# A third decay buffer, in SBUF, for the chunked scan of a state-space and expert layer

## The diff under test

A third decay buffer `dA_sbuf` is added in SBUF; the two others stay in PSUM. Chunk `q` uses buffer `q % 3`, so chunks 2, 5, ... 125 (42 of 128) use the new one. ScalarE writes the decays of chunk `q+2` after scan `q-1`. The tokens of the experts `xg` are put in the same SBUF tensor as the rows `fg` gathered later, where the scratch of the routing lies already. VectorE clears the first column of the new buffer's four states once, at the start.

```diff
+R_DECAY = 3
...
-        xg = sb("xg", [P, 2, HID])
...
-        fg = sb("fg", [P, TB, HID])
+        xg = fg = sb("fg", [P, TB, HID])
+        dA_sbuf = sb("dA_sbuf", [P, CW])
...
-        dA = [pb(f"dA{s}", [P, CW]) for s in range(2)]
+        dA = [pb(f"dA{s}", [P, CW]) for s in range(R_DECAY - 1)] + [dA_sbuf]
...
                 if q < 2:
-                    act.wait_ge(cleared, q + 1)
+                    act.wait_ge(cleared, q + 2)
...
-                if q >= 2:
-                    act.wait_ge(scan_done, q - 1)
+                if q >= R_DECAY:
+                    act.wait_ge(scan_done, q - R_DECAY + 1)
...
-                    last = nc.scalar.activation(dA[q % 2][...
+                    last = nc.scalar.activation(dA[q % R_DECAY][...
...
-                    if q + 1 < CHUNKS:
-                        exps(q + 1)
-                        if q == 0:
-                            skip(0)
-                        if (q + 1) % CH == 0:
-                            skip((q + 1) // CH)
+                    if q == 0:
+                        exps(1)
+                        skip(0)
+                    if q + 2 < CHUNKS:
+                        exps(q + 2)
+                    if q + 1 < CHUNKS and (q + 1) % CH == 0:
+                        skip((q + 1) // CH)
...
+            clear(R_DECAY - 1)
...
-                nc.vector.tensor_tensor_scan(st[:, q % R_STATE, :], dA[q % 2][:, :], st[:, q % R_STATE, :], 0.0,
+                nc.vector.tensor_tensor_scan(st[:, q % R_STATE, :], dA[q % R_DECAY][:, :], st[:, q % R_STATE, :], 0.0,
                                              ALU.mult, ALU.add).then_inc(scan_done, 1)
```

More of the change, by code:

```diff
@@ L609, in exps @@
                     act.wait_ge(delta_done, i // 2 + 1)
-                if q >= 2:
-                    act.wait_ge(scan_done, q - 1)
+                if q >= R_DECAY:
+                    act.wait_ge(scan_done, q - R_DECAY + 1)
                 for n in range(NC):
                     at = V_A + NC * c + n
-                    last = nc.scalar.activation(dA[q % 2][:, n * STEPS + 1:(n + 1) * STEPS], dl[:, i % R_DELTA, 1:STEPS],
+                    last = nc.scalar.activation(dA[q % R_DECAY][:, n * STEPS + 1:(n + 1) * STEPS], dl[:, i % R_DELTA, 1:STEPS],
                                                 ACT.Exp, scale=ch[:, j, at:at + 1])
```

## The computation

```python
proj = xn @ W_in.T
u, gate = jnp.split(proj, 2, axis=-1)
u = silu(causal_conv(u) + conv_b)                # 4 taps for each channel
dt, Bm, Cm = jnp.split(u @ Wx.T, [R, R + N], axis=-1)    # R = 32, N = 16
dt, Bm, Cm = rmsnorm(dt), rmsnorm(Bm), rmsnorm(Cm)
delta = softplus(dt @ Wdt.T + dt_bias)

def step(state, xs):
    d_t, B_t, C_t, u_t = xs
    dA = jnp.exp(d_t[..., None] * A)
    state = dA * state + (d_t * u_t)[..., None] * B_t[:, None, :]
    return state, jnp.einsum('bdn,bn->bd', state, C_t)

s = ((ys + u * D_param) * silu(gate)) @ W_out.T
selected = jnp.argmax(softmax(xn @ gate_w.T + gate_b), axis=-1)
ffn = xn @ expert_w[selected].T + expert_b[selected]
```

## Where the time went without the edit

| | before |
|---|---|
| median of three runs, us | 563.17 |
| profiled execution, us | 561.98 |
| its span, us | 560.2 |
| TensorE busy | 456.3 us (81%) |
| VectorE busy | 487.7 us (87%) |
| ScalarE busy | 361.9 us (65%) |
| GpSimd busy | 440.6 us (79%) |

### Profiler output for the unedited kernel

One profiled execution on the slowest core, in us unless ns is written; L12 is line 12 of the kernel. 1 busy time (PEld: TensorE's weight loads), 2 busy tenths in 40 slices (PEclk: granted clock), 3 DMA queues, 4 the chain that ended last, 5 costly groups with the idle time before them and its releaser, 6 DMA issues. The chain is left out here.

```text
span 560.2 us, 7029 instructions
## 1 busy us (share of the span) xinstructions
PE 456.3 (81%) x2192; PEld 334.6 (60%) x2192; DVE 487.7 (87%) x465; ACT 361.9 (65%) x798; POOL 440.6 (79%) x229
## 2 busy tenths in 40 slices
PE   6989998799848899989787689889685666687885
PEld 5767556556535567565557667757565554574752
DVE  4779899899958889999899899996889996899982
ACT  2472748677945656678857949575957765785530
POOL 2035639999856469899959999998679999999991
PEclk9976998999959999999997789899988795878989
DMA  8538302665306972346018400030015222000011
GB/s 286 221 116 343 126 23 90 228 235 215 132 2 197 394 259 108 131 154 224 19 39 315 156 20 0 1 94 2 0 45 169 108 58 75 0 2 19 2 56 38
DMA packets 21333, 65.86 MB, mean 118 GB/s; under 512 B 2768, under 2 KB 3024, under 8 KB 19120
## 3 DMA queue, kind: packets, MB, share of 16 engines
q1 hardware_dynamic: 18192, 56.50, 28.4%
q0 software_dynamic: 2256, 8.13, 4.1%
q10 hardware_dynamic: 848, 0.79, 0.5%
HBM read 53.22 MB, written 12.19 MB: 117 GB/s over the span
## 5 line engine op out<-in xcount | busy, mean ns | idle before, releaser
L512 POOL TENSOR_TENSOR st<-st,cb 128x1024 f32<-128x1024 f32 x128 | 299.8, 2358 | 62.6 <-DVE st L824 50.9
L824 DVE TENSOR_TENSOR_SCAN st<-dA,st 128x1024 f32<-128x1024 f32 x128 | 290.3, 2277 | 14.9 <-ACT dA L614 10.2
L614 ACT ACTIVATE dA<-dl,ch 128x255 f32<-128x255 f32 x512 | 212.7, 465 | 39.4 <-DVE st L824 38.7
L1030 PE MATMUL yp<-cst,st 128*128 128x128 f32 x1024 | 146.3, 300 | 15.2 <-POOL st L512 15.2
L1030 PEld LDWEIGHTS yp<-cst,st 128*128 128x128 f32 x1024 | 132.5, 157 | 27.1 <-POOL st L512 19.4
L813 DVE TENSOR_TENSOR st<-wp,bb 128x1024 f32<-128x1024 f32 x97 | 116.2, 1198 | 3.9 <-issue 3.6
L503 POOL TENSOR_TENSOR st<-wsb,bb 128x1024 f32<-128x1024 f32 x31 | 73.1, 2358 | 4.7 <-PE yp L1030 4.7
L1027 PE MATMUL mp<-shared,yd 128*128 128x256 f32 (+1 forms) x224 | 63.7, 439 | 7.1 <-ACT yd L730 3.5
L1027 PE MATMUL mp<-wg,xnt 128*128 128x512 f32 x128 | 61.7, 627 | 3.8 <-DVE ur L848 2.4
L1027 PE MATMUL mp<-shared,xgt 128*128 128x512 f32 x120 | 56.2, 612 | 4.5 <-DMA ebr<-in_exp_b 3.0
L1027 PEld LDWEIGHTS mp<-shared,yd 128*128 128x128 f32 x224 | 44.4, 204 | 21.1 <-issue 11.7
(11 more groups left out here) (123 smaller groups left out, 414.8 us busy)
## 6 DMA issues: line engine op xcount, KB each, us to landing
shared<-in_exp_w SPq DMA_DIRECT2D x15, 1024.0 KB, 5.2
cb<-bc_by_state SPq DMA_DIRECT2D x16, 512.0 KB, 5.7
bb<-bc_by_state SPq DMA_DIRECT2D x15, 512.0 KB, 4.7
tokens_by_expert<-xr POOLq DMA_DIRECT2D x1, 3840.0 KB, 13.4
xg<-tokens_by_expert SPq DMA_DIRECT2D x15, 256.0 KB, 5.5
ebr<-in_exp_b SPq DMA_DIRECT2D x15, 256.0 KB, 6.5
expert_rows<-yr SPq DMA_DIRECT2D x15, 256.0 KB, 2.1
shared<-in_x SPq DMA_DIRECT2D x8, 256.0 KB, 7.9
```

The costliest lines, as they stand in the source:

```text
L512: nc.gpsimd.tensor_tensor(st[:, q % R_STATE, :], st[:, q % R_STATE, :], cb[:, c * CW:(c + 1) * CW], ALU.mult).then_inc(cm_done, 1)
L614: last = nc.scalar.activation(dA[q % 2][:, n * STEPS + 1:(n + 1) * STEPS], dl[:, i % R_DELTA, 1:STEPS], ACT.Exp, scale=ch[:, j, at:at + 1])
L824: nc.vector.tensor_tensor_scan(st[:, q % R_STATE, :], dA[q % 2][:, :], st[:, q % R_STATE, :], 0.0, ALU.mult, ALU.add).then_inc(scan_done, 1)
L1030: return nc.tensor.matmul(o, src, ident, is_transpose=True, start=start, stop=stop, skip_group_check=True)
```

## Measured

The kernel now needs 10.4% more time.

The kernel takes 621.98 us with the change (median of four runs, 621.27 to 624.62), against 563.24 us before (four runs, measured beside it): a ratio of 1.1037, 95% interval 1.0999 to 1.1075. It is 58.7 us slower. The time lies inside the predicted range and 16 us above the 606 us predicted.

A forecast was written before the change was run, and what follows sets the result against it. The prediction took VectorE and GpSimd, both nearly full, to bound the chain. GpSimd's excess of 33 to 46 us, overlapping VectorE's 18 us, less some of 10.2 us, made a 43 us loss: 606 us, range 584 to 634.

The forecast's parts named there:

- The cause: In the chain, 42 scans with both inputs in SBUF and GpSimd's operations wait for each other; loss put at 43 us.
- GpSimd is held: Each of the chain's 42 SBUF scans takes 2.28 us from GpSimd, 96 us; 33 to 46 us exceed its idle time.
- VectorE's wait: Per SBUF scan in the chain, VectorE waits about half a GpSimd multiply, 1.2 us; 42 scans make 50 us.
- VectorE's idle time absorbs part: In the chain, VectorE's 32 us of idle time takes part of 50 us of waits; some 18 us are left.
- The gain from ScalarE: In the chain, VectorE's waits for ScalarE's exponentials vanish, 10.2 us in all; some of it is subtracted from the loss.
- The way to the other side: In the chain, GpSimd takes turns, VectorE's slack takes the waits, 10 us of exponentials are won: 553 us; faster 0.05.

## Afterwards

### Why the prediction was right, and where its sum missed

**The cause, as forecast.** The change made the kernel 58.7 us slower because the 42 scans whose decays lie in SBUF read both inputs from there, and such a scan and a GpSimd operation run one after the other. With the third buffer in SBUF, the shared home of `xg` and `fg`, and ScalarE's order of before (decays one chunk ahead) the kernel took 625.3 us; with only the source of those 42 scans moved back to PSUM it took 564.2 us, the time of the kernel before (ratio 1.0018, 0.9997 to 1.0040). Those scans then read the decays of the chunk before and compute something else, but the work is the same. So 61.2 us hang on the place of that one operand, and ScalarE's writes into SBUF and the shared home cost nothing that can be measured. ScalarE's new order is no cause either: the changed kernel, with that order, took 622.0 us, 3.3 us less than with the order of before. The trace of the kernel before already had the mechanism in a routing operation of 64 columns with both inputs in SBUF: it took 2.22 us beside a GpSimd multiply, and one of the same size took 0.22 us without one.

The Trainium skill, "SBUF — State Buffer", section "SBUF: two separate sides", says that VectorE with two SBUF inputs and GpSimd reading SBUF share a pair of ports as "an exclusive lock, not a bandwidth split". The trace agrees in both directions: a scan issued during a GpSimd multiply ended 2.15 us behind it, and the GpSimd product issued meanwhile took 4.36 instead of 2.36 us. The same section says that the one that starts first gets the ports and the other blocks for that instruction. In this trace a block could outlast that instruction: a scan that had come during a first GpSimd operation was also passed by three issued later and took 9.64 us.

**GpSimd is held: right, but oversized.** The prediction took the whole length of each scan from GpSimd, 96 us, set GpSimd's idle time against it and was left with 33 to 46 us; its loss of 43 us comes from there. GpSimd's busy time grew by 52.1 us only. Set against the same idle time, 12.3 to 15.5 us in 120 or 51 to 64 us in the 500 us of the chain, that leaves at most 1 us. A scan costs GpSimd only what GpSimd would have done meanwhile; where it had nothing to do, it lost nothing, and in the four longest cases it had run out of work by the time the scan went ahead.

**VectorE's wait: nearly right.** The prediction had half a multiply, 1.2 us, for each of 42 scans, 50 us. Measured were 57.2 us, or 1.36 us each, but not as an even half multiply: nine of the scans did not wait at all (2.26 to 2.30 us), and four that were overtaken waited 25.7 of the 57.2 us.

**VectorE's idle time absorbs part: wrong.** This is the step that failed. The prediction let 32 us of idle time swallow most of those 50 us and counted the 18 us left as overlapping GpSimd's share. The loss was 58.7 us, the waiting of 57.2 us to within 2 us, and VectorE's idle time was 72.5 us before and 74.9 us after: the waits drew nothing from it. With 21 instead of 42 scans from SBUF, and ScalarE one chunk ahead, VectorE waited 32.3 us, GpSimd was held for 23.8 us, and the kernel lost 33.3 us: the first waits cost as much as the later ones. VectorE's idle time lies scattered over its waits for other engines; why a held scan does not shorten those is not shown.

**The size came near partly by luck.** With both terms at their measured size, the prediction's own working gives 57.2 - 32 = 25 us from VectorE, next to nothing from GpSimd, and less some of the 10.2 us of waits for exponentials: 15 to 25 us instead of 58.7. The oversized hold of GpSimd stood in for VectorE's waits that no idle time took.

**The gain from ScalarE: nearly nothing.** The waits of the scans for exponentials, 10.2 us before, are gone. But with the scans from SBUF, ScalarE two chunks ahead took 622.0 us and one chunk ahead 625.3 us, and in the kernel after the scans wait 16.6 us for GpSimd's products instead of 4.4 us.

**The way to the other side did not come.** It assumed that GpSimd is not held but takes turns with the scan, and that VectorE's slack takes the waits. The GpSimd product stretched from 2.36 to 4.36 us says no to the first, the run with 21 scans from SBUF to the second.

### What to carry to other kernels

Before an operand of VectorE goes from PSUM to SBUF, look whether its other input lies in SBUF too and whether GpSimd is busy beside it; search the trace for a short operation of that kind with a long duration. On an engine as full as VectorE here (112.3 of 120 us in the chain), count the waiting of the held operation in full, and don't credit idle time that is scattered over other waits. Busy time includes being held: compare the durations of one form, not the shares.

### What the runs showed that was not expected

A held scan is not always next in line. In the trace of the changed kernel, three GpSimd operations issued later ran ahead of the scan that came at 324.31 us, while the scan that came at 314.50 us got in after the first; what decides it stays open.

Fewer such scans can wait longer each: with a wait added to ScalarE, by which it computes every third chunk's decays only one chunk ahead, 21 scans from SBUF waited 1.91 us each (40.2 us in all) and 42 scans waited 1.38 us each (58.1 us).

One wait in ScalarE's queue cost some 25 us by itself. With the exponentials of every third chunk held back until the scan two chunks before was over, ScalarE waited 152.4 us for scans instead of 74.8 us, and the kernel took 647.6 instead of 622.0 us; with all scans from PSUM and the same wait it took 585.8 us, against 563.0 us for the kernel before.
